# Delta-rule attention with a mixture of experts on eight cores: 16x16 blocks solved on VectorE, one Horner round, small operations moved

**Profile.** The page is one execution under the profiler, slowest core; times in us unless marked ns, Lnnn a source line. Parts: engine busy times, 40 slices in busy tenths (PEclk is TensorE's granted clock), DMA queues, the critical chain, the costliest instruction groups (busy, mean ns, idle before and its releaser), DMA issues.

```text
span 234.7 us, 4496 instructions; the slowest of 8 cores (226.4 to 234.7 us)
## 1 busy us (share of the span) xinstructions
PE 204.8 (87%) x1483; PEld 176.0 (75%) x1483; DVE 141.6 (60%) x470; ACT 109.8 (47%) x331; POOL 106.4 (45%) x165
## 2 busy tenths in 40 slices
PE   7289876849997999999989999999999999999910
PEld 2156554537996899988977899989999798888810
DVE  5234786786972974536866466773544387555275
ACT  3347672956749632575364244644335461322300
POOL 5682999999999710335156009800000040050230
PEclk9769999997999999999999999999999965999965
DMA  5781101212211121000203000203000000230231
GB/s 110 144 279 50 50 6 40 34 39 37 60 17 11 49 37 18 0 4 0 28 5 49 2 3 1 26 7 48 3 0 4 0 0 3 89 123 11 101 125 46
DMA packets 30407, 9.75 MB, mean 42 GB/s; under 512 B 23056, under 2 KB 29456, under 8 KB 30352
## 3 DMA queue, kind: packets, MB, share of 16 engines
q1 hardware_dynamic: 29696, 8.61, 16.1%
q0 software_dynamic: 256, 0.52, 0.9%
q10 hardware_dynamic: 432, 0.33, 0.9%
HBM read 6.44 MB, written 3.28 MB: 41 GB/s over the span
## 4 chain that ended last, share of the span: by engine, by line
PE 55%; POOL 20%; DVE 8%; issue 7%; DMA 4%; ACT 3%; SPq 2%; POOLq 0%; DVEq 0%; ACTq 0%
PE psB L1203 23%; PE psI L1203 18%; PE psA L1203 6%; PE psK L1203 6%; POOL k_pow L420 4%; DMA xin<-in_x_slots 4%; POOL store L468 3%; DVE store L825 3%; POOL a_rstd L394 2%; POOL inject L429 2%; POOL w_down_lo L495 2%; POOL store L437 1%; POOL a_nmr L392 1%; ACT Xf L593 1%; POOL far L445 1%
## 5 line engine op out<-in xcount | busy, mean ns | idle before, releaser
L516 POOL DMA_INDIRECT store<-expert_image,row_of x8 | 7.8, 975 | 26.9 <-DMA expert_image<-own_space 25.7
L507 POOL TENSOR_TENSOR hT_lo<-own_space,hT_hi 128x512 fp32r<-128x512 f32 x2 | 2.5, 1262 | 34.7 <-ACT hT_hi L723 34.7
L825 DVE TENSOR_TENSOR_SCAN store<-alpha,inject 128x512 f32<-128x512 f32 x8 | 13.3, 1663 | 7.6 <-POOL inject L429 7.6
L631 ACT ACTIVATE xin<-xin,a_nmr,a_rstd 128x128 f32<-128x128 f32 x32 | 13.1, 484 | 7.8 <-POOL a_nmr L397 7.8
L1203 PE MATMUL psI<-Xc,far 128*128 128x128 f32 x128 | 16.6, 276 | 0.0
L1197 PE MATMUL psB<-idle 128*128 128x512 bf16 x43 | 15.1, 483 | 1.2 <-DVE idle L778 1.2
L445 POOL TENSOR_TENSOR far<-U,far_full 128x512 f32<-128x512 f32 x8 | 10.1, 1274 | 13.0 <-PE psI L1203 13.0
L662 ACT ACTIVATE store<-store 128x128 f32<-128x128 f32 x32 | 9.8, 306 | 13.2 <-DVE store L817 13.0
L1203 PEld LDWEIGHTS psI<-Xc,far 128*128 128x128 f32 x128 | 15.5, 192 | 0.2
L903 DVE TENSOR_TENSOR Xc<-X8c,psI 128x128 f32<-128x128 f32 x24 | 6.8, 283 | 14.3 <-PE psI L1203 14.3
L420 POOL TENSOR_TENSOR k_pow<-kss_c,k_power 128x8 f32<-128x8 f32 x8 | 13.1, 1640 | 4.5 <-DVE kss_c L850 4.5
(11 more groups left out here) (258 smaller groups left out, 629.5 us busy)
## 6 DMA issues: line engine op xcount, KB each, us to landing
xin<-in_x_slots SPq DMA_DIRECT2D x9, 256.0 KB, 3.7
expert_image<-own_space SPq DMA_DIRECT2D x4, 512.0 KB, 2.7
own_space<-in_w_down_T SPq DMA_DIRECT2D x2, 512.0 KB, 7.6
l_image<-U SPq DMA_DIRECT2D x16, 32.0 KB, 1.7
Z8c<-t_image SPq DMA_DIRECT2D x4, 128.0 KB, 2.5
Z8f<-t_image SPq DMA_DIRECT2D x16, 32.0 KB, 2.5
t_image<-in_zeros SPq DMA_DIRECT2D x2, 128.0 KB, 6.5
block<-l_image SPq DMA_DIRECT2D x16, 8.0 KB, 2.0
```

What stands on the lines that cost most here:

```text
L631: act.activation(xin[n % XR][:, c, :], xin[n % XR][:, c, :], ACT.Identity, bias=a_nmr[m][:, c:c + 1], scale=a_rstd[m][:, c:c + 1]).then_in ...
L825: dve.tensor_tensor_scan(gamT[r], alpha0[m][:, :], flat(inject), 0.0, ALU.mult, ALU.add).then_inc(S.gamT_ready, 1)
```

**Old kernel.**

| what | value |
|---|---|
| time before, median of 3 runs | 237.93 us (234.72 to 246.74) |
| the profiled execution | 236.62 us, span 234.7 us on the slowest core (226.4 to 234.7 over the cores) |
| granted TensorE clock of the cores | 0.934 to 0.962 |
| busy in the span | TensorE matmul 204.8, VectorE 141.6, ScalarE 109.8, GpSimd 106.4 us |
| chain of work that ended last | TensorE 55%, GpSimd 20%, VectorE 8%, issue 7%, DMA 4%, ScalarE 3% |
| first piece of the chain on TensorE | 73.49 us; before it mostly GpSimd |
| longest waits of TensorE | 5.0 us for `store` of L817 (in 3), 4.6 us for `before` of L1100, 4.4 us for the load of `bo_col` |
| VectorE, mean of one | U (128x512) 0.68 us, a 128x64 step of the count 0.22 us, Y (128x128) 0.28 us |

**Reference program.**

```python
def step(S, ins):
    q_t, k_t, v_t, a_t, b_t, g_t = ins        # k normalised; a, b, g sigmoids
    trans = a_t * (I - b_t * outer(k_t, k_t))
    S = S @ trans + b_t * outer(v_t, k_t)
    return S, (q_t @ S) * g_t
# x = x + scan(layernorm(x)) @ Wo + bo ; then on xf = layernorm(x):
gates = softmax(xf @ w_router.T); topk_gates, topk_idx = top_k(gates, 2)
position_in_expert = cumsum(expert_mask) - 1            # over all 8 x 512 tokens
keep = position_in_expert < ceil(N / 8 * 1.25)
y = sum_e combine[:, e] * (silu(xf @ w_gate.T) @ w_down[e].T)
```

**Modification.**

`S8` goes from 8 to 16: the blocks solved on VectorE are 16x16, on 64 partitions, each as two 8x8 halves (solved together, 7 steps) and a corner from two products of 8x8 matrices. A 32x32 block then has two small blocks in a row, and one Horner round is left of three (`NI` 9 to 7 steps of an inverse). `Z8f`, the block-diagonal copy of the solved blocks, and its four loads per pair go; `i_Mt` multiplies by `Z8c` repeated, and ScalarE copies out four diagonal parts. The store of the blocks (`l_out`) is split by slot. On GpSimd only the powers stay of the layer norm's and the key norm's small operations; the rest is on VectorE, and 1/|k|^2 is a reciprocal there. The bias is loaded as one row and spread by a product on TensorE. The first state of each slot is copied by ScalarE. The scores are multiplied chunk by chunk. The last two slots are counted one by one from pairwise ranks. The call orders of all engines and the idle matmuls (`keep_clock`) are written anew: 29 idle ones beyond the first 14 before, 45 after, most of the added ones ahead of the first inverse.

```diff
-S8 = 8
+S8 = 16
-    NI = 9
+    NI = 7
...
             def l_out(u, m):
-                sp.wait_ge(S.U_ready, 2 * (u + 1))
+                sp.wait_ge(S.U_ready, 2 * u + m + 1)
...
             def t_in(u):
...
                 sp.dma_start(Z8c[:, :, :], t_image[u % 2].rearrange("c s t -> s c t")).then_inc(S.T8_in, 16)
-                for g in range(QUADS):
-                    rows = slice(g * Q, g * Q + Q)
-                    sp.dma_start(Z8f[rows, :, rows], t_image[u % 2].rearrange("c s t -> s c t")[rows]).then_inc(S.T8_in, 16)
...
             def a_rstd_pow(b):
-                pool.tensor_tensor(a_veps[m][:, :], a_mv[m][:, :, 1], a_eps[:, :], ALU.add).then_inc(S.a_veps_ready, 1)
-                pool.tensor_tensor(a_nmr[m][:, :], a_mv[m][:, :, 0], neg_one[:, :], ALU.mult).then_inc(S.a_nm_ready, 1)
                 pool.tensor_tensor(a_rstd[m][:, :], a_veps[m][:, :], neg_half[:, :], ALU.pow).then_inc(S.a_rstd_ready, 1)
-                pool.tensor_tensor(a_nmr[m][:, :], a_nmr[m][:, :], a_rstd[m][:, :], ALU.mult).then_inc(S.a_nmr_ready, 1)
-                pool.tensor_tensor(a_std[:, n, :], a_veps[m][:, :], a_rstd[m][:, :], ALU.mult).then_inc(S.std_ready, 1)
...
             def a_inject(b):
-                pool.tensor_tensor(k_pow[m][:, :, :], kss_c[m][:, :].unsqueeze(1).to_broadcast([P, 2, NC]), k_power[:, :, :],
-                                   ALU.pow).then_inc(S.knorm_ready, 1)
-                pool.tensor_tensor(beta_k[:, :], k_pow[m][:, 0, :], beta[m][:, :], ALU.mult).then_inc(S.betak_ready, 1)
...
             def a_values(b):
+                pool.wait_ge(S.kssc_ready, 2 * n + 1)
+                pool.tensor_tensor(k_len[m][:, :], kss_c[m][:, :], half[:, :], ALU.pow).then_inc(S.knorm_ready, 1)
...
             def first_state(b):
+                act.wait_ge(S.s_ps[m], (NC - 1) * u + 1)
+                act.activation(state[m][1][:, :, :], psB1[m][:, 0:2 * P].rearrange("p (a d) -> p a d", a=2), ACT.Copy).then_inc(S.first_ready[m], 1)
...
             def i_Mt(u, m):
-                act.activation(Mt[:, chunks(m), :], in_bank(m, width=P), ACT.Copy).then_inc(S.M_ready[m], 1)
+                for g in range(QUADS):
+                    rows = slice(g * Q, g * Q + Q)
+                    act.activation(Mt[rows, chunks(m), rows], psI[m][rows, :].rearrange("p (c t) -> p c t", c=NC)[:, :, 0:Q], ACT.Copy).then_inc(S.M_ready[m], 1)
...
+            def bias_spread():
+                act.wait_ge(S.bias_ps, 1)
+                act.activation(kvb_bias[:, :], psI[0][:, 0:KVR], ACT.Copy).then_inc(S.bias_ready, 1)
...
             def a_norm(b):
+                dve.scalar_tensor_tensor(a_veps[m][:, :], a_mv[m][:, :, 1], 1e-5, a_mv[m][:, :, 1], ALU.add, ALU.max).then_inc(S.a_aggr, 1)
+            def a_nm(b):
+                dve.wait_ge(S.a_rstd_ready, n + 1)
+                dve.scalar_tensor_tensor(a_nmr[m][:, :], a_mv[m][:, :, 0], -1.0, a_rstd[m][:, :], ALU.mult, ALU.mult).then_inc(S.a_nmr_ready, 1)
+                dve.scalar_tensor_tensor(a_std[:, n, :], a_veps[m][:, :], 1.0, a_rstd[m][:, :], ALU.mult, ALU.mult).then_inc(S.std_ready, 1)
...
             def a_kmax(b):
+                dve.reciprocal(k_inv[m][:, :], kss_c[m][:, :]).then_inc(S.kssc_ready, 1)
+                dve.scalar_tensor_tensor(beta_k[m][:, :], k_inv[m][:, :], 1.0, beta[m][:, :], ALU.mult, ALU.mult).then_inc(S.betak_ready, 1)
...
             def solve(u):
-                for i in range(1, S8):
-                    dve.scalar_tensor_tensor(product[:, 0:i, 0:i], block[:, 0:i, i].unsqueeze(1).to_broadcast([P, i, i]), -1.0,
-                                             block_inv[:, 0:i, 0:i].rearrange("p j k -> p k j"), ALU.mult, ALU.mult).then_inc(S.solve_steps, 1)
-                    last = dve.tensor_reduce(block_inv[:, i, 0:i], product[:, 0:i, 0:i], AX.X, ALU.add).then_inc(S.solve_steps, 1)
+                L, X = halves(block), halves(block_inv)
+                for i in range(1, H8):
+                    term = product[0:BLOCKS, 0:2 * i * i].rearrange("p (h k j) -> p h k j", h=2, k=i)
+                    dve.tensor_tensor(term, L[:, :, 0:i, i].unsqueeze(2).to_broadcast([BLOCKS, 2, i, i]),
+                                      X[:, :, 0:i, 0:i].rearrange("p h j k -> p h k j"), ALU.mult).then_inc(S.solve_steps, 1)
+                    dve.tensor_reduce(X[:, :, i, 0:i], term, AX.X, ALU.add, negate=True).then_inc(S.solve_steps, 1)
+                term = product[0:BLOCKS, :].rearrange("p (a b c) -> p a b c", a=H8, b=H8)
+                low = rows_of(block)[0:BLOCKS, 0:H8, H8:S8]
+                dve.tensor_tensor(term, low.rearrange("p l j -> p j l").unsqueeze(2).to_broadcast([BLOCKS, H8, H8, H8]),
+                                  X[:, 0, :, :].rearrange("p l k -> p k l").unsqueeze(1).to_broadcast([BLOCKS, H8, H8, H8]), ALU.mult).then_inc(S.solve_steps, 1)
+                dve.tensor_reduce(half_T[0:BLOCKS, :, :], term, AX.X, ALU.add).then_inc(S.solve_steps, 1)
+                dve.tensor_tensor(term, X[:, 1, :, :].unsqueeze(2).to_broadcast([BLOCKS, H8, H8, H8]),
+                                  half_T[0:BLOCKS, :, :].rearrange("p j k -> p k j").unsqueeze(1).to_broadcast([BLOCKS, H8, H8, H8]), ALU.mult).then_inc(S.solve_steps, 1)
+                dve.tensor_reduce(rows_of(block_inv)[0:BLOCKS, H8:S8, 0:H8], term, AX.X, ALU.add, negate=True).then_inc(S.solve_steps, 1)
...
+            def count_tail(b):
+                dve.wait_ge(S.score_ready[m], u + m)
+                step(1, dve.tensor_tensor(gap[:, :, :, :], sc.unsqueeze(2).to_broadcast([P, NC, E, E]), sc.unsqueeze(3).to_broadcast([P, NC, E, E]), ALU.subtract))
+                step(2, dve.tensor_tensor(above[:, :, :, :], gap[:, :, :, :], tie_bias[:, :, :].unsqueeze(1).to_broadcast([P, NC, E, E]), ALU.is_gt))
+                step(3, dve.tensor_reduce(rank[:, :, :], above[:, :, :, :], AX.X, ALU.add))
+                step(4, dve.scalar_tensor_tensor(rank[:, :, :], rank[:, :, :], 2.0, earlier[:, n - 1:n].unsqueeze(2).to_broadcast([P, NC, E]), ALU.is_lt, ALU.mult))
...
+            def bias_rows():
+                mm(psI[0][:, 0:KVR], one_row[:, :], bias_row[:, :]).then_inc(S.bias_ps, 1)
...
-            def i_Y(u, m, k):
-                if k == 0:
-                    pe.wait_ge(S.X8_ready, u + 1)
-                    pe.wait_ge(S.M_ready[m], u + 1)
-                else:
-                    pe.wait_ge(S.Y_ready[m], 3 * u + k)
-                by_chunk(m, lambda c: Mt[:, c, :], lambda c: repeated(Xc if k else X8c, c), P)
+            def i_Y(u, m):
+                pe.wait_ge(S.X8_ready, u + 1)
+                pe.wait_ge(S.M_ready[m], QUADS * (u + 1))
+                by_chunk(m, lambda c: Mt[:, c, :], lambda c: repeated(X8c, c), P)
```

More of the change, by code:

```diff
@@ L40, in gated_delta_moe_kernel @@
     MINI = Q // S8
-    NI = 9
+    NI = 7
     QUADS = P // Q
+    H8 = S8 // 2
+    INV = S8 * S8 + S8
     NB = 5
@@ L115, in gated_delta_moe_kernel @@
         kss_c = [sb(f"kss_c{p}", [P, NC]) for p in range(2)]
-        k_power = sb("k_power", [P, 2, NC])
-        k_pow = [sb(f"k_pow{p}", [P, 2, NC]) for p in range(2)]
+        k_inv = [sb(f"k_inv{p}", [P, NC]) for p in range(2)]
+        k_len = [sb(f"k_len{p}", [P, NC]) for p in range(2)]
         beta = [sb(f"beta{p}", [P, NC]) for p in range(2)]
-        beta_k = sb("beta_k", [P, NC])
+        beta_k = [sb(f"beta_k{p}", [P, NC]) for p in range(2)]
         inject = sb("inject", [P, NC, P])
@@ L124, in gated_delta_moe_kernel, with rows_of, halves @@
         U = [sb(f"U{p}", [P, NC2, P]) for p in range(2)]
-        block = sb("block", [P, S8, S8])
-        product = sb("product", [P, S8, S8])
-        block_inv = sb("block_inv", [P, S8, S8])
+        block = sb("block", [P, INV])
+        product = sb("product", [P, H8 * H8 * H8])
+        half_T = sb("half_T", [P, H8, H8])
+        block_inv = sb("block_inv", [P, INV])
+        def rows_of(t):
+            return t[:, 0:S8 * S8].rearrange("p (i j) -> p i j", j=S8)
+        def halves(t):
+            return t[0:BLOCKS, :].rearrange("p (h x) -> p h x", h=2)[:, :, 0:H8 * S8].rearrange("p h (i j) -> p h i j", j=S8)[:, :, :, 0:H8]
         far_full = sb("far_full", [P, P])
@@ L147, in gated_delta_moe_kernel @@
         mean_mat, bo_rep = pT
+        bias_row, one_row = product[0:1, 0:KVR], rhs[0][0:1, :]
         og = [sb(f"og{m}", [P, NC, P]) for m in range(2)]
@@ L191, in gated_delta_moe_kernel @@
         o_rt = [store[:, SPENT_2, 2 * T + n * G_MAX * E:2 * T + (n + 1) * G_MAX * E].rearrange("p (g e) -> p g e", e=E) for n in range(5)]
-        counted = sb("counted", [P, 2, E])
+        counted = sb("counted", [P, 1 + TAIL, E])
+        gap, above = [store[:, SPENT_2, 2 * T + 5 * G_MAX * E + n * NC * E * E:2 * T + 5 * G_MAX * E + (n + 1) * NC * E * E].rearrange("p (c a b) -> p c a b", c=NC, a=E) for n in range(2)]
+        rt_end = 2 * T + 5 * G_MAX * E + 2 * NC * E * E
+        rank = store[:, SPENT_2, rt_end:rt_end + NC * E].rearrange("p (c e) -> p c e", c=NC)
```

(103 more changed lines are left out.)

429 lines of the change are left out of this document (195 added, 234 removed).

**After the run.** New time over old: 0.943, so faster.

The kernel after took 221.77 us (median of 10 runs, 219.39 to 222.22) against 237.74 us for the kernel before (10 runs); the ratio is 0.943, 95% interval 0.938 to 0.949: 5.7% faster. Some executions of the kernel before are slow ones, with a core at a lower clock, and every ratio compares fast executions alone, in which the kernel before takes about 235 us, so the gain is 13.3 us. The profiled execution took 221.67 us, its span on the slowest core is 219.9 us (216.6 to 219.9 over the cores), granted clock 0.949 to 0.967.

What follows compares the result with a forecast made beforehand. The prediction took GpSimd to bound the kernel before 73 us, with VectorE the next limit there, and TensorE from then on; 14 + 5 + 2 = 21 us from 238 gave 217 us, between 209 and 226.

Steps and rivals of the forecast that it cites:

- TensorE bounds the kernel from about 73 us: From about 73 us on: TensorE is the limit; 64 dropped products take 16.6 us off it, 14 us counted.
- GpSimd sets the pace of the front: Before 73 us: GpSimd limits; moving small operations frees roughly 10 us, VectorE becomes the next limit, 5 us gain taken.
- At the end 2 us: At the end: ranking one batch in five steps instead of fourteen saves about 2 us of TensorE's 4.6 us wait.
- The low clock of 180 to 200 us: Between 180 and 200 us: the clock, at 0.75, stays a loss of a few us somewhere.
- The strongest way to the other side: Each inverse delayed 3 to 4 us by longer solves and VectorE work, TensorE saving lost: 239 us; within 2% 0.03.
- The added idle matmuls fill waits: In TensorE's order: the added idle matmuls only fill its waits; no size given.

**Why the prediction was right in its direction and range, and too large in size.**

**What the gain is made of.** The prediction was 217 us, in a range of 209 to 226; the kernel after takes 221.8 us, 0.943 of the time before. The forecast took 21 us from 238, and the measured gain is 13.3 us from the 235 that the ratios go by: the time came out nearer than the gain, and that is luck with the base. The main cause of the gain is TensorE time: with the 64 products of the two dropped Horner rounds issued again, and nothing else changed, the kernel took 233.7 us, 12.1 us more, nearly the whole gain. Beside it stand two effects of the part ahead of the recurrence that almost cancel: the moved small operations are worth 7.5 us (229.3 us with them back on GpSimd), and the four operations that the solve has more cost 6.9 us (214.5 us without them). The end gives 1.9 us. These do not have to add up, since each was taken from the kernel after by itself; 12.1 + 7.5 - 6.9 + 1.9 = 14.6 against 13.3 us measured.

**TensorE bounds the kernel from about 73 us, and 14 of the 16.6 us of dropped products come off the end.** Right, a little large: 12.1 us. On a core at full clock TensorE was busy 9.3 us less between the first product of the recurrence and the last score product, and 2.5 us of it came back as idle time. But the step left out its condition. The new inverse in the old orders, with no other part of the change, took 255.9 us, 1.086 of the time before, although it saves the same products. VectorE stands 7 to 9 us in a solve while TensorE runs out of what VectorE makes next; TensorE waits 3 to 4 us three times, its clock fell behind each of these waits, and behind one of 3.13 us it was 0.50 for 12 us. With the solve shortened by its four last operations the same kernel took 236.5 us, 0.990 of the time before (0.958 to 1.021). So in the old orders the long solve costs about 22 us, and even without it they show no gain clear of the noise. In the new orders the longest wait of TensorE between the first recurrence product and the last score product is 0.9 us, and there the rounds pay. That it is the place of the solves in these orders is argued from these waits; the new orders were not tried with the old inverse, so what they give by themselves is not known. The Trainium skill, TensorE: Matmul & The Clock Gate, section on HAM oscillation, says that idle time of the PE brings its clock down and the next work starts cold; this trace agrees, with the 0.50 behind the wait of 3.13 us.

**GpSimd sets the pace of the front, the move of its small operations frees 10 us there, and 5 us are left once VectorE is the next limit.** This is the step that failed in size: 7.5 - 6.9 leaves about 0.6 us, not 5. GpSimd did set the pace: the move is worth 7.5 us. But the solve took it back. The prediction priced it at 2.7 us more, four operations at the 0.68 us of a 128x512 product; the two products took 1.03 and 1.07 us and the sum 3.46 us. The larger miss is that it was counted once, as a load on VectorE, and not as a delay of the first inverse. TensorE waits 5.1 us for an operation that stands behind the first solve in VectorE's order, and behind that wait its clock is 0.54 and 0.50 from 55 to 61 us. Without the four operations the wait is 1.5 us, the clock stays at 1.00, and the first product of the first inverse comes 5.3 us sooner after the start of the solve (14.0 against 19.3 us on core 0). In the kernel after this product started 2.2 us later than before (63.9 against 61.7 us on core 0), although the solve began 3.0 us sooner. From it to the first product of the recurrence it then took 13.5 instead of 18.7 us, and 3.5 us of these 5.2 are the rounds, since it is 17.0 us with their products issued again. So the 3.0 us by which the recurrence starts sooner come from the inverse, and ahead of it nothing was gained. GpSimd held up the first solve besides: it took 9.8 us from its first operation to its last, the second one, beside a nearly idle GpSimd, 6.9 us; the last section has the lines.

**At the end 2 us.** Right in size: from the last score product to the end 11.3 us became 9.4 to 9.6, and TensorE's wait for the count fell from 4.6 to 2.7 us. The new count was not taken out by itself.

**The low clock of 180 to 200 us stays a loss of a few us somewhere.** Wrong for that place. Before, two of eight cores had a clock of about 0.75 there (0.50 and 0.57 from 190 on), and the stretch from the first recurrence product to the last score product took 142.5 and 143.1 us on them against 137.9 to 140.4 elsewhere; after, it was 131.1 to 131.8 us on all, with a clock of 1.00 in those 20 us. The metric is the slowest core, so this is part of the gain in the profiled executions: the slowest core gained 14.8 us (234.7 to 219.9), core 0 gained 11.6. What brings the clock down there was not tried: TensorE was busy all the time around it. A loss to the clock did stay, but behind the first solve, as said above.

**The strongest way to the other side: longer solves hold back each inverse, 239 us.** The mechanism was the right one and too cheap. It is what the old orders show (255.9 us), with the clock as the part that the prediction did not price. In the new orders it holds back the first inverse alone; behind the first recurrence product no such wait is left.

**The added idle matmuls fill waits.** Right: without 34 of them, old and added ones, the kernel took 221.4 us, ratio to before 0.939 (0.929 to 0.948).

**What to carry to other kernels.**

Work taken from the busiest engine is worth its time only while that engine does not wait for the engine that took the work over. When a long step is put on an in-order engine, look in its order for what the busiest engine needs next and move that ahead of the step. Price the wait with the clock behind it: one of 3.13 us here was followed by 12 us at 0.50, an estimated 8 to 9 us together. Price an operation on small blocks by rows of such operations: the 64x512 products on two SBUF inputs took 1.03 and 1.07 us where a 128x512 product with one input from PSUM took 0.68. Why was not tried.

**What the runs showed of the hardware that was not expected.**

VectorE operations with two inputs in SBUF wait for long GpSimd operations, but not for every one. The first solve of the kernel after, VectorE and GpSimd:

```profile
46.22 1.03 DVE L918 TENSOR_TENSOR product<-block,block_inv 64x8 f32<-64x8 f32 x1
...
47.48 0.79 DVE L918 TENSOR_TENSOR product<-block,block_inv 64x18 f32<-64x18 f32 x1
...
48.50 0.20 DVE L918 TENSOR_TENSOR product<-block,block_inv 64x32 f32<-64x32 f32 x1
...
49.45 0.99 DVE L918 TENSOR_TENSOR product<-block,block_inv 64x72 f32<-64x72 f32 x1
...
50.73 1.03 DVE L918 TENSOR_TENSOR product<-block,block_inv 64x98 f32<-64x98 f32 x1
```

```profile
45.96 1.27 POOL L479 TENSOR_TENSOR store<-store,decay_row 128x512 f32<-128x512 f32 x1
47.20 1.03 POOL L437 TENSOR_TENSOR inject<-eye,beta_k 128x512 f32<-128x512 f32 x1
48.20 1.00 POOL L445 TENSOR_TENSOR k_len<-kss_c,half 128x4 f32<-128x4 f32 x1
49.27 1.04 POOL L448 TENSOR_TENSOR store<-store,k_len 128x512 f32<-128x512 f32 x1
50.27 1.31 POOL L506 TENSOR_TENSOR w_down_lo<-own_space,w_down_hi 128x512 fp32r<-128x512 f32 x1
```

And the same product in the second solve:

```profile
72.95 0.16 DVE L918 TENSOR_TENSOR product<-block,block_inv 64x8 f32<-64x8 f32 x1
```

The 64x8 product of 46.22 us took 1.03 us; in the second solve it took 0.16. It ended with GpSimd's `store` operation (45.96 + 1.27 us), the next one, of 64x18, with `inject` (47.20 + 1.03 us), the one of 64x72 with the next `store` (49.27 + 1.04). But the 64x32 product at 48.50 us ran its normal 0.20 us in the middle of GpSimd's 128x4 power of 1.00 us, so this power, long as it is, did not hold VectorE. The reductions, with one input, took 0.15 to 0.25 us throughout. The Trainium skill, SBUF — State Buffer, section on the two separate sides, says that a VectorE operation with two SBUF inputs and a GpSimd operation that reads SBUF lock each other out for the whole instruction; the 512-element operations here agree, the power, which reads `kss_c` and `half` in SBUF, does not, and the measurement decides.
